# Routed experts in whole fp32 products, read from the input, and gathers that wait by choice and tile

## What was changed

Gate and up of the routed experts are no longer formed of split parts: each is a plain fp32 product per half of D, four products to a task in place of twelve. The ring holds an expert's gate, up and down weights as the input has them (one load of 384 KB in place of two of 512 and 128 KB), and only the shared expert's two halves are split and stored beforehand. The transposed rows are copied once, by VectorE, where before ScalarE made the high part and VectorE the low one. The gathers of batch 0, and those of the first five choices of batch 1, no longer wait for the stores that the whole choice needs: each waits for those that its own token tile needs, by a register load and four semaphore waits of its own. The ring's room in SBUF and the list of buffers for gathered rows move with this. In the diff "..." stands for hunks left out (renamed semaphores and the counts that follow from fewer splits).

```diff
@@ -91,9 +91,8 @@
 WORD = 16
 BIG = 16384.0
 GU = 2 * ND * I
-RING, WC = 8, 2 * GU
-PRE, WITH_PRE = 6, 5
-PRE_LAST = EX - PRE * WITH_PRE
+RING, WC = 8, GU + D
+WITH_PRE = 5
 NEWTON = range(NC, B * NC + 2)
 NS = B * NT
 NTASK = NS + B * PT
...
@@ -101,6 +100,7 @@
 NSH = SI // I
 TAIL = 36
 COMBINE = NT + PT + 6
+BY_CHOICE = TOPK + 5
 LAST_ROUTED = NT + B * PT - 1
 BY_DVE = 5
 BY_PE = NT - BY_DVE
...
@@ -294,7 +294,7 @@
     def sem(name):
         return ctx.enter_context(nc.semaphore("s_" + name))
 
-    ws = nc.dram_tensor("ws", [EX, P, 2 * GU], F32, kind="Internal").ap()
+    ws = nc.dram_tensor("ws", [NSH, P, 2 * GU], F32, kind="Internal").ap()
     xs = [nc.dram_tensor(f"xs_{b}", [TILES * P, D], F32, kind="Internal").ap() for b in range(B)]
 
 
...
@@ -330,9 +330,10 @@
     slots = [sb(f"slots{b}", [P, NT, TOPK], mybir.dt.int32) for b in range(B)]
     ck = [sb(f"ck{b}", [P, NT, TOPK]) for b in range(B)]
     tiles, base, end = sb("tiles", [P, E]), sb("base", [P, E]), sb("end", [P, E])
-    number_int = sb("number_int", [1, TILES], mybir.dt.int32)[:, :]
     number, owner = sb("number", [1, TILES]), sb("owner", [1, TILES])
+    number_int = owner[:, :].bitcast(mybir.dt.int32)
     need = [sb(f"need{b}", [1, TOPK], mybir.dt.int32) for b in range(B)]
+    need_at = [sb(f"need_at{b}", [1, NT * TOPK], mybir.dt.int32) for b in range(B)]
     owners = [sb(f"owners{b}", [1, TILES // WORD], mybir.dt.int32) for b in range(B)]
     bit, gain = sb("bit", [1, TILES]), sb("gain", [1, TILES])
     bits = sb("bits", [1, TILES // WORD])
...
@@ -368,23 +369,21 @@
         expT_b0 = sb("expT", [E, S], F32, routing)
 
 
-    ring_cols = sb("ring", [P, RING * WC], F32R)
-    above_ring = sb("above_ring", [P, 4 * D])
+    below_ring = sb("below_ring", [P, 12 * D])
+    ring_cols = sb("ring", [P, RING * WC])
     shared_gu = [sb(f"shared_gu{n}", [P, 2 * GU], F32R)[:, :] for n in range(NSH)]
     shared_down = [sb(f"shared_down{n}", [P, D])[:, :] for n in range(NSH)]
-    down_cols = sb("ring_down", [P, RING * D])
-    ring_down = [down_cols[:, n * D:(n + 1) * D] for n in range(RING)]
     ring = [ring_cols[:, n * WC:(n + 1) * WC] for n in range(RING)]
-    later = sb("later", [P, 4 * D])
+    later = sb("later", [P, 12 * D])
     with ExitStack() as routing:
         room_b1 = [sb(f"late_room{n}", [P, S], F32, routing) for n in range(3)]
-    yg = [sb(f"yg{n}", [P, D])[:, :] for n in range(24)]
+    yg = [sb(f"yg{n}", [P, D])[:, :] for n in range(20)]
 
     yg += [t[:, d, n * D:(n + 1) * D].bitcast(F32) for t in (xT_hi, xT_lo) for d in range(ND) for n in range(S // D)]
-    yg += [t[:, n * D:(n + 1) * D] for t, count in ((later, 4), (above_ring, 4), (raw_a, 4)) for n in range(count)]
+    yg += [t[:, n * D:(n + 1) * D] for t, count in ((later, 12), (below_ring, 12), (raw_a, 4)) for n in range(count)]
     yg += [xn[:, t, :] for t in range(NT)]
     xq = [sb(f"xq{n}", [P, 4, D])[:, :, :] for n in range(XQ)]
-    xs_hi, xs_lo = [[t[:, n * NQ:(n + 1) * NQ] for n in range(2)] for t in (a_hi, a_lo)]
+    xsT = [sb(f"xsT{n}", [P, NQ])[:, :] for n in range(2)]
     sg, h = [[sb(f"{w}{n}", [P, 2 * I])[:, :] for n in range(2)] for w in ("sg", "h")]
     hT = [sb(f"hT{n}", [P, 2 * I])[:, :] for n in range(2)]
     yq = [sb(f"yq{n}", [P, 4 * D])[:, :] for n in range(YQ)]
...
@@ -479,36 +478,32 @@
         sp.dma_start(rw[:, :, :], router).then_inc(s_in, 16)
         sp.dma_start(bias_bc[:, :], bias.partition_broadcast(P)).then_inc(s_in, 16)
         for n in range(2):
-            sp.dma_start(raw[n][:, 0:GU], experts[n][:, 0:GU]).then_inc(s_raw[n], 16)
+            sp.dma_start(raw[n][:, 0:GU], experts[E + n][:, 0:GU]).then_inc(s_raw[n], 16)
             sp.sem_inc(s_ws[n], WS0)
         sp.wait_ge(s_const, CONSTS)
 
-        def store_split(e, p, k, last):
-
-            sp.wait_ge(s_pre, p * PRE + k + 1)
-            sp.dma_start(ws[e], split_to[k % 2][:, 0:2 * GU].bitcast(F32)).then_inc(s_ws[k % 2], 16)
-            if not last:
-                sp.dma_start(raw[k % 2][:, 0:GU], experts[e + 2][:, 0:GU]).then_inc(s_raw[k % 2], 16)
-
-        def pair(p, now, then, count, fill):
+        def store_split(k):
+
+            sp.wait_ge(s_pre, k + 1)
+            sp.dma_start(ws[k], split_to[k][:, 0:2 * GU].bitcast(F32)).then_inc(s_ws[k], 16)
+
+        def pair(p, now, then, storing, fill):
 
             sp.wait_ge(s_a, 2 * (p + 1))
             if then is not None:
                 sp.dma_start(raw_a[:, :], w_a[then]).then_inc(s_raw_a, 16)
-            if count:
-                store_split(p * PRE, p, 0, False)
+            if storing:
+                store_split(0)
             sp.wait_ge(s_o[1], p + O0)
             sp.dma_start(raw_o[:, 1, :], w_o[now * 2 + 1]).then_inc(s_raw_o[1], 16)
-            for k in range(1, min(count, 3)):
-                store_split(p * PRE + k, p, k, count < PRE and k >= count - 2)
+            if storing:
+                store_split(1)
             sp.wait_ge(s_b, p + 1)
             if then is not None:
                 sp.dma_start(raw_b[:, :], w_b[then]).then_inc(s_raw_b, 16)
             sp.wait_ge(s_o[0], p + 1)
             if then is not None:
                 sp.dma_start(raw_o[:, 0, :], w_o[then * 2]).then_inc(s_raw_o[0], 16)
-            for k in range(3, count):
-                store_split(p * PRE + k, p, k, count < PRE and k >= count - 2)
             if fill:
                 for rows in xs:
                     to = rows.rearrange("(i t p) d -> i p t d", i=PAIRS, p=P)[now]
...
@@ -516,23 +511,22 @@
                         .then_inc(s_zeroed, 16)
 
         with sp.Fori(0, WITH_PRE) as i:
-            pair(i, i, i + 1, PRE, True)
+            pair(i, i, i + 1, False, True)
         for p in range(WITH_PRE, PAIRS):
-            pair(p, p, (p + 1) % PAIRS, PRE_LAST * (p == WITH_PRE), True)
+            pair(p, p, (p + 1) % PAIRS, p == WITH_PRE, True)
         with sp.Fori(0, PAIRS - 1) as i:
-            pair(PAIRS + i, i, i + 1, 0, False)
-        pair(NP - 1, PAIRS - 1, None, 0, False)
+            pair(PAIRS + i, i, i + 1, False, False)
+        pair(NP - 1, PAIRS - 1, None, False, False)
 
         def relay(b, place):
 
             sp.wait_ge(s_ring[place % RING if b == 0 else (-1 - place) % RING],
-                       32 * (place // RING + (1 if b == 0 else E // RING)))
+                       16 * (place // RING + (1 if b == 0 else E // RING)))
             sp.sem_inc(s_w, 1)
 
         def load(slot, which):
 
-            sp.dma_start(ring[slot].bitcast(F32), ws[which]).then_inc(s_ring[slot], 16)
-            sp.dma_start(ring_down[slot], experts[which][:, GU:]).then_inc(s_ring[slot], 16)
+            sp.dma_start(ring[slot], experts[which]).then_inc(s_ring[slot], 16)
 
         def until_done(b, e):
 
...
@@ -541,7 +535,8 @@
 
         sp.wait_ge(s_tables, 1)
         for n in range(NSH):
-            sp.dma_start(shared_gu[n].bitcast(F32), ws[E + n]).then_inc(s_shared, 16)
+            sp.wait_ge(s_ws[n], WS0 + 16)
+            sp.dma_start(shared_gu[n].bitcast(F32), ws[n]).then_inc(s_shared, 16)
             sp.dma_start(shared_down[n], experts[E + n][:, GU:]).then_inc(s_shared, 16)
         sp.wait_ge(s_pv, PV0 + NP * TRS)
         for e in range(E):
...
@@ -667,11 +662,10 @@
             pool.wait_ge(s_bank, p * BANKED + 1)
             split(o_hi[1][:, :], o_lo[1][:, :], raw_o[:, 1, :], count, s_o[1])
 
-        def pre_split(p, k, count):
-
-            pool.wait_ge(s_raw[k % 2], 16 * (PRE // 2 * p + k // 2) + 16)
-            pool.wait_ge(s_ws[k % 2], 16 * (PRE // 2 * p + k // 2) + WS0)
-            split(split_to[k % 2][:, 0:GU], split_to[k % 2][:, GU:2 * GU], raw[k % 2][:, 0:GU], count, s_pre)
+        def pre_split(k, count):
+
+            pool.wait_ge(s_raw[k], 16)
+            split(split_to[k][:, 0:GU], split_to[k][:, GU:2 * GU], raw[k][:, 0:GU], count, s_pre)
 
         def scatter(b, i):
 
...
@@ -689,8 +683,8 @@
         def pair(b, p, order, x_before):
             early = b == 0
             looped = not isinstance(p, int)
-            own = PRE if looped and early else PRE_LAST * (not looped and p == WITH_PRE)
-            n = (6 + PRE) * p + 5 if own else 6 * p + 5 + EX
+            own = not looped and p == WITH_PRE
+            n = 6 * p + 5 + (0 if looped or own else NSH)
             if order is not LAST:
                 pool.wait_ge(s_raw_a, 16 * p + 32)
                 pool.wait_ge(s_x, x_before)
...
@@ -750,6 +741,14 @@
             pool.indirect_dma_start(
                 yg[n], None, xs[b],
                 bass.IndirectOffsetOnAxis(ap=slots[b][:, t, k:k + 1], axis=0)).then_inc(s_yg[n], 16)
+
+        def stored_up_to(b, slot):
+
+            quad = pool.value_load(slot, min_val=0, max_val=TILES * P - 1) >> 9
+            for n in range(YQ):
+                stored = ((quad + (YQ - n)) >> 2) + b * PT // 2 // YQ
+                pool.wait_ge(s_ys[n], stored * 16 + YS0)
+            pool.sem_inc(s_need, 1)
 
         pool.wait_ge(s_slots, 2)
```

(69 more changed lines are left out.)

## What the kernel has to compute

```python
x = x + attn(layernorm(x))                                   # 16 heads of 128, causal
y = layernorm(x)
topk_idx, topk_w = route(y, router_weight, bias)             # 8 of 32 experts, weights sum to 2.5
coeff = zeros(T, E).at[arange(T)[:, None], topk_idx].add(topk_w)
for g, u, d, c in zip(gate, up, down, coeff.T):              # g, u: 128 x 256; d: 256 x 128
    out += c[:, None] * ((silu(y @ g.T) * (y @ u.T)) @ d.T)
shared = silu(y @ shared_gate.T) * (y @ shared_up.T) @ shared_down.T
x = x + out + shared
```

## The kernel as it stood

| | us |
|---|---|
| median of 3 runs | 1417.62 (1416.4 to 1421.63) |
| the profiled execution | 1413.93, its span 1412.1 |
| PE busy / PEld busy | 1329.2 (94%) / 1171.6 (83%) |
| DVE busy / ACT busy / POOL busy | 906.7 (64%) / 720.9 (51%) / 571.0 (40%) |
| chain that ended last | PE 79%, DVE 7%, issue 4%, DMA 4%, ACT 3% |
| moved by DMA | 195.98 MB, mean 139 GB/s |
| loads of `ring` from `ws` | 56 of 512 KB |
| loads of `ring_down` from the input | 56 of 128 KB |
| splits stored to `ws` | 34 of 512 KB |
| tiles loaded to `xq` / stored from `yq` | 48 of 512 KB / 48 of 512 KB |

### Its profile

How to read it: one execution, slowest core, us unless ns; L and a number is a source line. 1 busy time by engine, 2 the same in 40 slices (tenths; PEclk the granted TensorE clock), 3 DMA queues, 4 the chain that set the end, 5 groups by cost and what they waited for, 6 DMA issues and landing times.

```text
span 1412.1 us, 28535 instructions
## 1 busy us (share of the span) xinstructions
PE 1329.2 (94%) x8578; PEld 1171.6 (83%) x8578; DVE 906.7 (64%) x1875; ACT 720.9 (51%) x1688; POOL 571.0 (40%) x587
## 2 busy tenths in 40 slices
PE   5999999999999899999899999999889998989897
PEld 4888888888888788887788888888779887978786
DVE  5667666676667868687876666666776532345445
ACT  2655555555555555554455555555455453545443
POOL 5535525355132223213052645441003664556454
PEclk9999999999999999999999999999999998999999
DMA  3253553535533000000011211020459997899863
GB/s 117 83 172 109 184 169 125 171 105 187 166 118 108 12 20 16 20 12 20 12 48 44 67 37 63 26 85 0 157 195 323 359 344 238 306 365 370 289 197 113
DMA packets 128246, 195.98 MB, mean 139 GB/s; under 512 B 10400, under 2 KB 99744, under 8 KB 128160
## 3 DMA queue, kind: packets, MB, share of 16 engines
q1 hardware_dynamic: 64752, 110.04, 23.4%
q10 hardware_dynamic: 51120, 51.26, 10.7%
q0 software_dynamic: 12288, 33.57, 6.8%
HBM read 107.79 MB, written 87.03 MB: 138 GB/s over the span
## 4 chain that ended last, share of the span: by engine, by line
PE 79%; DVE 7%; issue 4%; DMA 4%; ACT 3%; another core or an unknown queue 2%; SPq 1%; ACTq 0%; POOL 0%; POOLq 0%; DVEq 0%
PE ps_s L782 8%; PE ps_t L841 8%; PE ps_s L784 7%; PE ps_s L783 7%; PE ps_x L782 6%; PE ps_x L783 6%; PE ps_x L784 6%; PE ps_z L782 5%; PE ps_z L784 4%; PE ps_z L783 4%; DMA ring_down<-experts_dram 3%; PE ps_z L1006 3%; PE ps_t L1006 3%; PE ps_s L975 2%; PE ps_t L782 2%
## 5 line engine op out<-in xcount | busy, mean ns | idle before, releaser
L1116 ACT ACTIVATE prob<-ps_s,neg_max 128x128 f32<-128x128 f32 (+7 forms) x256 | 189.4, 741 | 256.5 <-DVE neg_max L1312 252.2
L1327 DVE TENSOR_TENSOR pT_lo<-ps_t,pT_hi 128x512 fp32r<-128x512 f32 (+2 forms) x320 | 189.6, 604 | 105.8 <-ACT pT_hi L1132 95.7
L1132 ACT ACTIVATE pT_hi<-ps_t 128x512 fp32r<-128x512 f32 (+2 forms) x320 | 161.4, 533 | 96.2 <-PE ps_t L841 94.0
L1312 DVE TENSOR_REDUCE neg_max<-ps_s 128x1 f32<-128x128 f32 (+7 forms) x256 | 187.0, 749 | 14.0 <-PE ps_s L784 8.2
L679 POOL DMA_INDIRECT xs<-xn,slots x128 | 126.0, 985 | 140.1 <-PE ps_z L1006 66.5
L841 PE MATMUL ps_t<-ident,prob 128*128 128x128 f32 x1152 | 170.7, 274 | 9.9 <-ACT prob L1116 4.7
L841 PEld LDWEIGHTS ps_t<-ident,prob 128*128 128x128 f32 x1152 | 136.7, 140 | 33.6 <-DVE pT_lo L1327 5.7
L782 PE MATMUL ps_s<-k_hi,q_hi 128*128 128x512 f32 (+2 forms) x384 | 154.8, 403 | 0.0
L1524 DVE TENSOR_TENSOR h<-sg,ps_s 128x256 f32<-128x256 f32 x112 | 46.9, 419 | 160.4 <-ACT sg L1166 117.9
L782 PE MATMUL ps_s<-ring,a_hi 128*128 x384 | 125.6, 327 | 14.7 <-SPq L530 13.3
L784 PE MATMUL ps_s<-k_hi,q_lo 128*128 128x512 f32 (+2 forms) x384 | 133.6, 348 | 0.0
(11 more groups left out here) (306 smaller groups left out, 3684.1 us busy)
## 6 DMA issues: line engine op xcount, KB each, us to landing
ring<-ws SPq DMA_DIRECT2D x56, 512.0 KB
xs<-taken SPq DMA_DIRECT2D x16, 1536.0 KB, 9.7
xq<-xs ACTq DMA_DIRECT2D x48, 512.0 KB
xs<-yq ACTq DMA_DIRECT2D x48, 512.0 KB
ws<-split_to SPq DMA_DIRECT2D x34, 512.0 KB, 3.0
raw<-experts_dram SPq DMA_DIRECT2D x34, 256.0 KB, 3.4
raw_a<-w_a_dram SPq DMA_DIRECT2D x15, 512.0 KB, 4.5
ring_down<-experts_dram SPq DMA_DIRECT2D x56, 128.0 KB
```

What stands on the lines that cost most here:

```text
L1116: act.activation(prob[c][:, j, 0:width(r)], ps_s[r % 2][:, 0:width(r)], ACT.Exp, bias=neg_max[:, r:r + 1], accum_out=row_sum[:, c, j:j + 1 ...
L1132: act.activation(to, ps_t[m % 2][:, j * P:], ACT.Copy).then_inc(s_hi, 1)
L1312: dve.tensor_reduce(neg_max[:, r:r + 1], ps_s[r % 2][:, 0:width(r)], AX.X, ALU.max, negate=True).then_inc(s_max, 1)
L1327: dve.tensor_tensor(lo, ps_t[m % 2][:, j * P:], hi.bitcast(F32), ALU.subtract).then_inc(s_bank_free, 1)
```

## Timing with the edit

New time over old: 1.0032, so close to no change.

The changed kernel took 1419.41 us (median of 40 runs, 1416.47 to 1422.93), the kernel before 1414.69 us in the same comparison (40 runs, 1410.37 to 1421.63): ratio 1.0032, 95% interval 1.0024 to 1.004. It is slower by a third of a per cent, 4.7 us. The profiled execution has a span of 1418.7 us (before 1412.1), PE busy 95% of it, and moves 156.06 MB in place of 195.98 MB.

The account below looks back on a forecast made before the run. The prediction took TensorE to set the pace where the change acts. From 1417.6 us it added 32 for the products and took off 24 for weight waits, 1426 us; it predicted 1425 us, between 1405 and 1438.

Parts of the forecast that it names:

- "slower": Case for the whole kernel: slower than before by over half a per cent; chance 0.50.
- "within half a per cent": Case for the whole kernel: time within half a per cent of the kernel before; chance 0.33.
- Four fp32 products cost 0.33 us more than twelve fp32r products: TensorE's step of a routed task: 1.74 us in place of 1.40, adding 32 us over 96 tasks.
- Waits for weights: TensorE's waits in the experts' part: loads shrink from 640 to 384 KB an expert, giving back 24 us.
- the bound: Most that weight waits could return in the experts' part: 29 us idle and some 10 by clock, 39 us.
- the share of six tenths: Part of the 39 us of weight waits expected back, 24 us, as loads stay one behind the other.
- The gathers' register load and waits hide behind the gather ahead: GpSimd's gathers: a register load and four waits each add no time; a choice's first gather has the usual 0.30 us.
- The gather that waited for a store catches up off the path: GpSimd: a gather once waited 7.7 us for a store; it catches up off the path, counted as nothing.
- Splits gone from attention, and ScalarE's copy, are off the path: Attention splits free GpSimd and DMA, not awaited by TensorE; ScalarE loses a copy per task; both counted as nothing.

## Review

### Why the prediction came out too high

The main cause of the measured outcome: the new products and loads make the kernel 0.7% faster (0.9927 of the kernel before, with the gathers waiting by choice as before), and the gathers' own register loads and waits make it 1.1% slower again (1.0032 / 0.9927, from two comparisons), because GpSimd can then issue a gather every 1.67 us at best where it was 1.25, and 104 gathers take 194.0 us in place of 172.2. The same loads and waits put alone into the kernel before cost it 0.4% (1.0044). The whole is 0.33% slower, 4.7 us. The prediction was 1425 us on a base of 1417.6, 7.4 us or 0.5% slower. The direction and the range of 1405 to 1438 us were right; but the likeliest of its three cases, "slower" by over half a per cent, did not come, and 0.33% falls into "within half a per cent", which had a chance of a third.

- **Four fp32 products cost 0.33 us more than twelve fp32r products, 32 us in all.** Right. The row of the down products gave 0.217 us a record; the new products took 1.73 us a task, and the step of TensorE went from 2.93 to 3.25 us. This was the price of the new work, and it was read from work of the same type and width that the kernel already did.
- **Waits for weights: at most 39 us to get back, of which 24 were expected.** Mis-sized by half, and this is the term that failed. From the first routed task's down product to the end of the routed tasks the kernel took 338.3 us before and 322.6 after; with 32 us more of products, some 48 us were given back, twice the 24. With the gathers waiting by choice as before it was already some 40 (329.7 us), the whole of the bound: the share of six tenths, argued from loads that stay one behind the other, is the larger part of the error. The bound itself was a little low. Over the whole routed part TensorE was idle 31 us (busy 307.48 of 338.3) at a granted clock of 0.97, which by the same reckoning is some 10 us more, 41 us; the rest of the 48 is not explained by these rows. The smaller load was not what gave most of it back: with a further 256 KB loaded for each expert, so that its load was 640 KB again, the routed part was only 2.7 us longer and the whole 6 to 11 us. What gave back the rest is open.
- **The gathers' register load and waits hide behind the gather ahead.** Wrong: put at nothing, they cost 21 us at the end. It rested on one place, the start of a choice, where such a sequence stood ahead of one gather in eight and the gap was the usual 0.30 us. A sequence ahead of every gather made the gap 0.73 us, the last gathers stood behind when TensorE had finished the routed tasks, and the time from there to the end was 56.2 us in place of 34.2. By themselves 104 register loads whose value is not used, or 104 sets of four waits without arithmetic, left gathers at 1.25 us and the time at 0.9946 and 0.9937 of before; a load with one wait made from it gave 1.29 us, with four 1.67. This fits a sum of the sequencer's work that is free up to about 1.25 us and in full beyond.
- **The gather that waited for a store catches up off the path.** Not contradicted. With waits by choice and the new products one gather stood 5.8 us, and two steps of TensorE behind it took 11.1 us in place of 6.5; but they waited for ScalarE, held by a release that the trace doesn't name, and with one wait for each gather a gather stood 5.3 us while TensorE's steps stayed at 3.25 us. The routed part was 7 us shorter with waits by token tile (322.6 against 329.7 us), 4.6 of them in those two steps; why is open.
- **Splits gone from attention, and ScalarE's copy, are off the path.** Right for the splits: over 40 to 1000 us PE was busy 938.8 us before and 938.7 after, while POOL's busy time there fell from 358.7 to 285.8 us. The copy was not tried alone.

The two errors had opposite signs: 24 us more were given back and 21 us more spent than forecast. That the direction and the size came out as near as they did (32 - 48 + 21 = 5 us, against 32 - 24 = 8 forecast) is luck; neither of the two terms was right.

What stays open: how much of the returned time is owed to TensorE's longer step, which asks for fewer bytes a microsecond, how much to one load in place of two and to the copy that ScalarE no longer makes, and why gathers that run slower, or wait by tile, spare TensorE up to 22.5 us in the routed part of the kernel before. The waits by tile and the slower pace of the gathers were not tried apart in the routed part.

### What to carry to other kernels

Price added sequencer work (register loads, arithmetic, waits on registers) at the rate at which it will recur: one case that hides says that there is slack for one, not for one at every instruction. Compare what an off-path engine needs for a step with the step itself, and look at the end of the kernel, where the time by which a queue has fallen behind is paid. When waits are to be given back, measure the loss as step times against an undisturbed step, and not as idle time alone, which leaves out what a lower clock costs.

### What the runs showed of the hardware

- A gather of 128 rows of 1 KB occupies GpSimd for 0.95 us and starts 1.25 us after the one before at best; a register load and one wait made from it add 0.04 us to that, each further wait 0.13 us. The sequencer works while a gather runs: the arithmetic and waits for the next one stand at 1367.38 to 1367.91, and the gather that started at 1367.04 ran to 1367.99. The Trainium skill, "TensorE: Matmul & The Clock Gate", opening table, gives GpSimd a strict first-in first-out queue of eight instructions; the trace agrees so far as the sequencer was ahead of the running gather, and no run here shows the depth.
- An fp32 product of 256 columns takes 0.43 us with the clock at its upper level, 2.4 GHz (two records, 0.217 us apart), an fp32r one 0.117 us: three fp32r products cost 0.35 us, less than the one fp32 product that replaces them.
- The granted clock fell behind TensorE's waits in the tail: it is 0.82 over the tail of the kernel after against 1.00 before, and 0.50, the lower level of 1.2 GHz, from 1388.17 to 1391.00. At 1388.62, behind 5.47 us of idle time, four records of down products took 1.92 us and not 1.03; from 1402.50 to 1403.40 the clock was full again. The timeline of PE and the window, kernel after:

```profile
1388.17 0.66 PE L990 MATMUL ps_t<-ident,h 128*128 128x128 f32 x2 [5.47 <-DVE h L1526]
...
1388.62 1.92 PE L1009 MATMUL ps_z<-shared_down,hT 128*128 128x256 f32 x4
```

```profile
1388.17:1391.00 2.83, 2.83 (x8) 2.38 (x9) 0.19 (x1) 1.25 (x4) 2.12 (x3) 0.50 0.31 93
```
